# Weight sums and norm rows to ScalarE, a new order in the first attention slots, and part of the loading issued from GpSimd

**Profile.** The page is one execution under the profiler, slowest core; times in us unless marked ns, Lnnn a source line. Parts: engine busy times, 40 slices in busy tenths (PEclk is TensorE's granted clock), DMA queues, the critical chain, the costliest instruction groups (busy, mean ns, idle before and its releaser), DMA issues.

```text
span 151.9 us, 3827 instructions
## 1 busy us (share of the span) xinstructions
PE 144.1 (95%) x1427; PEld 123.7 (81%) x1427; DVE 102.9 (68%) x260; ACT 78.0 (51%) x176; POOL 74.3 (49%) x111
## 2 busy tenths in 40 slices
PE   6989989869999999999999999999999999999893
PEld 2458959758988989989877988988889988989792
DVE  0569985799857768769746675767577478649721
ACT  0687588615546455454637334443447977159200
POOL 3307462799210899997999967115510133010000
PEclk9999999999999999999999999999999999999999
DMA  4999747899996698733333100210011100030011
GB/s 112 356 307 360 262 124 180 305 231 231 223 212 146 202 259 200 262 132 132 131 130 136 59 0 0 63 35 15 15 30 30 35 2 0 4 101 35 0 69 69
DMA packets 11882, 19.73 MB, mean 130 GB/s; under 512 B 1972, under 2 KB 8820, under 8 KB 11608
## 3 DMA queue, kind: packets, MB, share of 16 engines
q1 hardware_dynamic: 11128, 18.53, 42.9%
q10 hardware_dynamic: 704, 0.90, 2.1%
q0 software_dynamic: 32, 0.07, 0.1%
HBM read 12.15 MB, written 0.92 MB: 86 GB/s over the span
## 4 chain that ended last, share of the span: by engine, by line
PE 71%; DVE 13%; DMA 4%; ACT 4%; issue 3%; POOL 2%; SPq 1%; ACTq 0%; DVEq 0%
PE bank L1069 12%; PE bank L1085 10%; PE bank L1161 7%; PE bank L1351 7%; PE bank L1308 7%; PE bank L1199 5%; DMA wk_s<-wk 4%; PE bank L1369 4%; PE bank L1188 4%; PE bank L1362 3%; DVE nmax L849 3%; PE bank L1177 3%; PE bank L1207 2%; POOL part_s L410 2%; PE bank L1297 2%
## 5 line engine op out<-in xcount | busy, mean ns | idle before, releaser
L557 ACT ACTIVATE pt_s<-bank 112x448 f32<-112x448 f32 x32 | 16.5, 542 | 15.8 <-PE bank L1188 15.7
L849 DVE TENSOR_REDUCE nmax<-bank 112x4 f32<-112x448 f32 x32 | 18.3, 615 | 0.4 <-PE bank L1177 0.4
L456 POOL TENSOR_TENSOR x_s<-x_s,b_s 112x256 f32<-112x256 f32 x8 | 5.8, 728 | 21.7 <-DVE x_s L927 16.2
L371 POOL TENSOR_SCALAR low_s<-w_s,thr 128x512 f32<-128x512 f32 x8 | 12.6, 1581 | 5.3 <-DMA k_st<-part_s 5.3
L689 DVE BATCH_NORM_STATS2 stats<-x_s 112x6 f32<-112x256 f32 x24 | 9.6, 422 | 6.1 <-DMA x_s<-x 5.6
L372 POOL TENSOR_SCALAR w_s<-w_s,thr 128x512 f32<-128x512 f32 x8 | 12.6, 1571 | 0.0
L410 POOL TENSOR_TENSOR part_s<-rest_s,part_s 128x448 bf16<-128x448 f32 x8 | 8.3, 1038 | 8.3 <-ACT part_s L479 8.3
L1161 PE MATMUL bank<-k_st,q_st 96*112 96x112 bf16 x128 | 11.9, 215 | 0.4 <-issue 0.4
L1308 PE MATMUL bank<-p2t_s,ctx_r 125*128 125x112 f32 x96 | 12.0, 275 | 0.0
L1161 PE MATMUL bank<-q_st,k_st 96*112 96x112 bf16 x128 | 11.9, 215 | 0.0
L1188 PE MATMUL bank<-ms_s,sel_s 128*112 128x112 bf16 x128 | 11.9, 215 | 0.0
(11 more groups left out here) (138 smaller groups left out, 366.0 us busy)
## 6 DMA issues: line engine op xcount, KB each, us to landing
ctx_t<-ctx_cols SPq DMA_DIRECT2D x4, 750.0 KB, 17.8
ctx_r<-ctx_rows SPq DMA_DIRECT2D x4, 750.0 KB
w_s<-w_t SPq DMA_DIRECT2D x2, 1024.0 KB, 8.4
q_st<-part_s SPq DMA_DIRECT2D x12, 112.0 KB, 4.1
k_st<-part_s SPq DMA_DIRECT2D x12, 112.0 KB, 3.6
q_st<-part_s SPq DMA_DIRECT2D x6, 224.0 KB, 5.6
k_st<-part_s SPq DMA_DIRECT2D x6, 224.0 KB, 7.2
x_s<-x SPq DMA_DIRECT2D x2, 448.0 KB, 6.5
```

The source lines that it names most:

```text
L371: pool.tensor_scalar(low_s[:, c % 2, :], wf[:, sl], thr[:, 2, i:i + 1], None, ALU.is_lt).then_inc(low_ok, 1)
L557: act.activation(pt_s[:, g, :, :], banks[2 + g % 2][0:S, 0:GH * S].rearrange("p (h s) -> p h s", h=GH), ACT.Exp, scale=DH ** -0.5).then_in ...
L849: dve.tensor_reduce(nmax[:, b % 2, GH * g:GH * g + GH], banks[score_bank(b, g)][0:S, 0:GH * S].rearrange("p (h s) -> p h s", h=GH), AX.X, ...
```

**Old kernel.**

| | before |
| --- | --- |
| median of three runs | 154.06 us (153.93 to 156.06) |
| the profiled execution | 153.75 us |
| its span in the trace | 151.9 us |
| TensorE busy | 144.1 us (95%) |
| VectorE busy | 102.9 us (68%) |
| ScalarE busy | 78.0 us (51%) |
| GpSimd busy | 74.3 us (49%) |
| granted TensorE clock | full in all 40 slices |
| chain that ended last | TensorE 71%, VectorE 13%, DMA 4%, ScalarE 4%, GpSimd 2% |

**Task.**

```python
def _ternary(w):
    scale = jnp.maximum(jnp.mean(jnp.abs(w)), 1e-08)
    w_t = jnp.clip(jnp.round(w / scale), -1.0, 1.0)
    return w + jax.lax.stop_gradient(w_t - w)

x = x + attn(layernorm(x))            # qkv = x @ w_qkv + b_qkv; softmax(q k / 4 + mask) v; @ w_out + b_out
x = x + xattn(layernorm(x), ctx, ctx) # q Wq, ctx Wk, ctx Wv; softmax with the mask of the key rows
h = gelu(layernorm(x) @ ternary(W1).T + b1)   # W1 is (1024, 256)
x = x + h @ ternary(W2).T + b2                # W2 is (256, 1024)
```

**Patch.**

- VectorE keeps two of the four half sums of the feed-forward weights, the first half of W1 and the second half of W2. The other two go to ScalarE, as an absolute value with an accumulated sum, after its last `second_part` and ahead of the shift of batch 0 and the two weight casts.
- Normalised rows of batches 4 and 5 are made by ScalarE.
- Orders up to slot 1 change: ScalarE copies the second half's columns (`rows_out(1)`) ahead of the last `second_part` of that half; VectorE adds the value biases in another order, some of them between the remainders.
- TensorE adds the weight sums in slot 1 and no longer in slot 2, and in each slot turns the shift after both groups of values and no longer between them.
- GpSimd issues the load of W2 and three of the copies of the second unit, ahead of `third_part` 4 to 7; before, SP issued these. It makes ternary the second half of W2 first, then W1, then the rest of W2, and waits for the copies after two pieces.

```diff
+POOL_COPIES = 3
+
...
+        def wait_stacks(eng, unit):
+
+            by_pool = POOL_COPIES if unit == 1 else 0
+            eng.wait_ge(qk_ld[unit], 16 * (2 * COPIES - by_pool))
+            if by_pool:
+                eng.wait_ge(qk_pool, 16 * by_pool)
+
...
         V_BANK = (4, 5, 2, 3, 4, 5, 7, 5)
-        V_FREE = (0, 0, 0, 0, 1, 2, 0, 6)
+        V_ORDER = (2, 0, 3, 1, 4, 5, 6, 7)
+        V_FREE = (0, 0, 0, 0, 2, 4, 0, 6)
...
         POOL_LOW = (2, 4)
+        TERNARY = ((1, 2), (1, 3), (0, 0), (0, 1), (0, 2), (0, 3), (1, 0), (1, 1))
+        W1_TERNARY, ALL_TERNARY = 6, 8
...
                 sp.dma_start(dst[:], src).then_inc(ld_c, 16)
-            def ffn_weights(i):
-                w, src = ((w1_s, w1_t), (w2_s, w2_t))[i]
-                sp.dma_start(w[:].rearrange("p a b -> p (a b)"), src).then_inc(ld_w[i], 16)
-
...
-            ffn_weights(0)
+            sp.dma_start(w1_s[:].rearrange("p a b -> p (a b)"), w1_t).then_inc(ld_w[0], 16)
             for unit in range(len(UNITS)):
                 for side, j in ((0, 0), (0, 1), (1, 0), (0, 2), (1, 1), (1, 2)):
-                    stack(unit, side, j)
-                if unit == 0:
-                    ffn_weights(1)
+                    if (unit, side, j) != (1, 1, 0):
+                        stack(unit, side, j)
...
-            for of in qk_ld:
-                sp.wait_ge(of, 32 * COPIES)
+            for unit in range(len(UNITS)):
+                wait_stacks(sp, unit)
             sp.wait_ge(vp_ok, B)
             for c in range(4):
                 ctx_cols_load(c)
                 ctx_rows_load(c)
-            sp.wait_ge(tern_ok, KD * F // TC)
+            sp.wait_ge(tern_ok, W1_TERNARY)
...
-            def ternary(i):
-
-                pool.wait_ge(thr_ok, 2)
+            def ternary(n):
+
+                i, c = TERNARY[n]
-                for c in range(KD * F // TC):
-                    n = KD * F // TC * i + c
-                    sl = slice(TC * c, TC * c + TC)
-                    after(pool, tern_ok, n - 1)
-                    pool.tensor_scalar(low_s[:, c % 2, :], wf[:, sl], thr[:, 2, i:i + 1], None, ALU.is_lt).then_inc(low_ok, 1)
-                    pool.tensor_scalar(wf[:, sl], wf[:, sl], thr[:, 1, i:i + 1], None, ALU.is_gt).then_inc(low_ok, 1)
-                    pool.wait_ge(low_ok, 2 * n + 2)
-                    pool.tensor_tensor(tf[:, sl], wf[:, sl], low_s[:, c % 2, :], ALU.subtract).then_inc(tern_ok, 1)
+                sl = slice(TC * c, TC * c + TC)
+                after(pool, tern_ok, n - 1)
+                pool.tensor_scalar(low_s[:, n % 2, :], wf[:, sl], thr[:, 2, i:i + 1], None, ALU.is_lt).then_inc(low_ok, 1)
+                pool.tensor_scalar(wf[:, sl], wf[:, sl], thr[:, 1, i:i + 1], None, ALU.is_gt).then_inc(low_ok, 1)
+                pool.wait_ge(low_ok, 2 * n + 2)
+                pool.tensor_tensor(tf[:, sl], wf[:, sl], low_s[:, n % 2, :], ALU.subtract).then_inc(tern_ok, 1)
...
                 third_part(n)
+            pool.dma_start(w2_s[:].rearrange("p a b -> p (a b)"), w2_t).then_inc(ld_w[1], 16)
+            pool.wait_ge(p1_ok, 4)
+            for c in range(POOL_COPIES):
+                pool.dma_start(k_st0[c:QK:COPIES, 1].rearrange("p h t -> p (h t)"),
+                               part0_s[:, 1, 0, 1].rearrange("p k t -> p (k t)")).then_inc(qk_pool, 16)
             for n in range(4, 8):
                 third_part(n)
             pool.wait_ge(xnp_ok, 2 * KD)
             pool.memset(ones_s[:], 1.0).then_inc(ones_ok, 1)
             pool.wait_ge(ld_c, 16 * 4)
-            pool.wait_ge(xn_ok, B - 2)
-            pool.wait_ge(mid_ok, 2)
+            pool.wait_ge(xn_ok, B - HB)
+            pool.wait_ge(xna_ok, HB)
...
                 pool.tensor_scalar(thr[:, j, :], thr[:, 0, :], c, None, ALU.mult).then_inc(thr_ok, 1)
-            for of in qk_ld:
-                pool.wait_ge(of, 32 * COPIES)
-            ternary(0)
+            pool.wait_ge(thr_ok, 2)
+            for n in range(2):
+                ternary(n)
+            for unit in range(len(UNITS)):
+                wait_stacks(pool, unit)
+            for n in range(2, 4):
+                ternary(n)
             inverse_root(1, 0)
-            ternary(1)
+            for n in range(4, len(TERNARY)):
+                ternary(n)
...
                 act.copy(wh_s[:, blk, :, cols], wqkv_s[:, blk, :, cols]).then_inc(wh_ok, 1)
+
+            def shift_out(b):
+                act.wait_ge(mt_ok, b + 1)
+                after(act, st_p, NG * (b - 1))
+                act.wait_ge(ld_s, 64)
+                act.copy(ms_s[0:NH, b % 2, :], shift_bank(b)).then_inc(hi_ok, 1)
...
             deviation(1)
-            for n in range(1, 4):
-                first_part(n)
-                second_part(n - 1)
+            first_part(1)
+            second_part(0)
+            first_part(2)
+            act.wait_ge(away_ok, 2)
+            for b in range(HB, HB + 2):
+                act.activation(xn_s[:, b, :], x_s[:, b, :], ACT.Identity, bias=root[:, 0, 2, b:b + 1],
+                               scale=root[:, 0, 3, b:b + 1]).then_inc(xna_ok, 1)
+            second_part(1)
+            first_part(3)
+            second_part(2)
+            rows_out(1)
             second_part(3)
-            rows_out(1)
...
             second_part(7)
+            for i, kk in ((0, 1), (1, 0)):
+                act.wait_ge(ld_w[i], 16)
+                w = (w1_s, w2_s)[i][:].rearrange("p a b -> p (a b)")
+                n = KD * F // 2
+                act.activation(low_s[:, i, :].bitcast(BF16), w[:, n * kk:n * kk + n], ACT.Abs,
+                               accum_out=wsum[:, i, kk:kk + 1]).then_inc(wsa_ok, 1)
+            shift_out(0)
             act.wait_ge(ld_wx, 32)
             act.copy(wout_h[:], wout_s[:]).then_inc(woh_ok, 1)
             act.copy(wvt_h[:], wvt_s[:]).then_inc(woh_ok, 1)
-
-            def shift_out(b):
-                act.wait_ge(mt_ok, b + 1)
-                after(act, st_p, NG * (b - 1))
-                act.wait_ge(ld_s, 64)
-                act.copy(ms_s[0:NH, b % 2, :], shift_bank(b)).then_inc(hi_ok, 1)
...
                     heads_out(b - 2)
-                shift_out(b)
+                if b >= 1:
+                    shift_out(b)
...
                 dve.wait_ge(begin_ok, done + 4)
+                if h:
+                    dve.scalar_tensor_tensor(root[:, 0, 2, cols], mv[:, 0, cols, 0], -1.0, root[:, 0, 3, cols],
+                                             ALU.mult, ALU.mult).then_inc(away_ok, 1)
...
             root_end(1)
-            normalize(xn_s[:, 4, :], 0, 4, xn_ok)
-            normalize(xn_s[:, 5, :], 0, 5, xn_ok)
             remainder(1)
             normalize(xn_s[:, 6, :], 0, 6, xn_ok)
             normalize(xn_s[:, 7, :], 0, 7, xn_ok)
             remainder(2)
+            add_value_bias(2)
+            add_value_bias(0)
             remainder(3)
-            for b in range(HB):
-                add_value_bias(b)
+            add_value_bias(3)
             rows_low(1)
+            add_value_bias(1)
             weight_sum(0, 0)
             for n in range(4, 8):
                 remainder(n)
-            weight_sum(0, 1)
...
                 row_max(b, 1)
-                if b == 1:
-                    weight_sum(1, 0)
+                if b == 2:
+                    weight_totals()
...
                     heads_low(b - 2)
-                if b == 2:
-                    weight_totals()
...
             dve.wait_ge(xnp_ok, 4)
-            dve.wait_ge(tern_ok, 2 * KD * F // TC)
+            dve.wait_ge(tern_ok, ALL_TERNARY)
...
                     for i in range(HB):
-                        if first + h == 0:
-                            pe.wait_ge(*((xn_ok, i + 1), (xna_ok, i - 1))[i // 2])
+                        if first:
+                            pe.wait_ge(xn_ok, first + HB * h + i - 3)
+                        elif i // 2 == h:
+                            pe.wait_ge(xn_ok, HB // 2 * h + i % 2 + 1)
                         else:
-                            pe.wait_ge(xn_ok, first + HB * h + i - 1)
+                            pe.wait_ge(xna_ok, HB // 2 * h + i % 2 + 1)
...
                 if 4 <= n < 6:
-                    pe.wait_ge(v_ok, n - 1)
+                    pe.wait_ge(v_ok, V_ORDER.index(n - 2) + 1)
...
-                pe.wait_ge(ws_ok, 4)
+                pe.wait_ge(ws_ok, 2)
+                pe.wait_ge(wsa_ok, 2)
...
                     value_rows(B - 1)
-                if b == 2:
+                if b == 1:
                     weight_sums()
-                shift_to_columns(b)
                 if b >= 1:
                     values(b - 1, 1)
+                shift_to_columns(b)
...
                 if b in (0, 2, HB):
-                    pe.wait_ge(qk_ld[b // 2], 32 * COPIES)
+                    wait_stacks(pe, b // 2)
...
             weighted_context(B - 2)
-            pe.wait_ge(tern_ok, KD * F // TC)
+            pe.wait_ge(tern_ok, W1_TERNARY)
...
```

(8 more changed lines are left out.)

**Effect.** The kernel now needs 2.7% more time.

The changed kernel took 157.98 us (median of four; 157.79 to 159.60) against 154.36 us before (median of four): the two medians are 2.3% apart, and the ratio from the runs is 1.0269, with a 95% interval of 1.0222 to 1.0316. It became slower by 2.2 to 3.2% where about 1.0 us (0.6%) faster was forecast, and the time lies above the range. The profiled execution took 158.12 us with a span of 156.3 us (before 151.9 us).

What follows compares the result with a forecast made beforehand. Handing on between engines bounds the kernel until slot 2, then a nearly always busy TensorE. In sum 1.5 - 0.9 + 0.2, with 0.2 us for smaller waits: about 1.0 us faster, 153.1 us, between 151.8 and 154.4.

Steps and rivals of the forecast that it cites:

- the danger: Before slot 2: W2 landing at 34 us would delay ScalarE's sum and batch 0's shift, giving about 154.8 us.
- the 31 us assumed: Load of W2: issued near 22 us beside the copies, it should land about 31 us.
- forecast 1.2 to 1.9 us: Start of slot 1: estimated 1.2 to 1.9 us earlier than before the change.
- the forecast one: Path to slot 1: VectorE's 1.21 us weight sum and most of the 0.69 us columns wait leave it.
- the 0.69 us for the columns: Before slot 1: TensorE's idle time for ScalarE's copy of the columns, most of which should go.
- the remaining sum: Slot 1: TensorE waits for VectorE's 1.21 us sum behind the last row maximum, costing about 0.9 us.
- The shift behind both value groups: In the slots: moving the shift there costs nothing where TensorE is full; given no size.
- the weight sums that slot 2 no longer adds: Slot 2: without this adding on TensorE, it gains some 0.2 us.

**Why the prediction was wrong.**

**The main cause** is the earlier load of W2. Its 1024 KB, issued from GpSimd at 22.0 us, were under way until about 29.2 us, beside the last copies of the first unit, which SP issued between 22.6 and 24.6 us. Between 23 and 26 us SP's queue moved 0.07 MB, where before the change it moved 0.54 MB in this stretch. The last copy landed 8.0 us after its issue, where before the change it took 2.3 us. TensorE, which had finished its projections at about 27.4 us, waited 4.73 us for it, and slot 0 started at 32.10 us instead of 28.08 us. With W2 alone moved to GpSimd in the kernel before, the time was 158.32 us (ratio 1.0271); with W2 alone moved back in the changed kernel it was 152.96 us (0.991). So this one line accounts for the loss, and the rest of the change is a gain of 0.9% (0.5 to 1.3%).

**Nearly half of the price is the clock.** TensorE's granted clock fell to half during the idle 4.7 us and stayed there for most of slot 0, so that the stretch from slot 0 to slot 1 took 6.42 us. With 22 matmuls whose results nobody uses put into the wait the clock stayed full, the same stretch took 3.95 us, and the kernel took 155.54 us. By the ratios to the kernel before, 1.0269 as changed, 1.0109 with TensorE kept busy and 0.991 with W2 back on SP, some 1.6% (2.5 us) is the clock and 2.0% (3.1 us) the later copies themselves.

**The step that failed.** The prediction did name the load of W2 as the danger, but asked only when W2 would land and who waits for it: ScalarE's sum and the shift of batch 0. In the changed kernel this did not happen; W2 landed at 29.2 us, earlier than the 31 us assumed, and the sum ran without a wait. What was left out is what W2 does to others on its way. The first unit's copies had no term in the sum. They were not on the chain that ended last before the change: the last of them landed at about 26.4 us, and TensorE came to slot 0 at 28.08 us, 1.7 us later. In the changed kernel they cost TensorE 4.73 us of idle time and, by the clock that fell in it, about 2.5 us more. The trace before had a warning: at 22 to 24 us, the stretch into which the load was moved, the DMA engines had a share of 0.64 without it.

**Another queue does the same.** Issued from ScalarE's queue, at 20.6 us, W2 left the last copy 7.3 us to its landing, and the kernel took 157.61 us. The Trainium skill says, in "DMA: Bandwidth & Descriptors", section "Issuing engines are not separate DMA queues", that transfers run on the same 16 DMA engines and interleave, whichever engine started them. The runs agree: SP's queue moved 0.07 MB between 23 and 26 us beside W2 from GpSimd and 0.06 MB beside W2 from ScalarE, against 0.54 MB with W2 behind the copies on their own queue. Moving a load to another queue saves an issue on SP; here the load also lost its place behind the copies and started 2.8 us or more earlier (22.0 and 20.6 us instead of 24.8 us). Which of the two matters was not told apart: no run issued W2 from another queue as late as SP had.

**What held, and for which reason.** With W2 back on SP slot 1 started 1.77 us earlier than before (31.96 instead of 33.73 us; forecast 1.2 to 1.9 us). The way was not quite the forecast one. The first matmul of the second half started 0.84 us earlier in the changed kernel, as expected from the 0.69 us for the columns, but slot 0 gained nothing by it even with W2 back: it started at 28.05 us instead of 28.08 us, because TensorE waited 0.79 us for the same copies. The gain arose inside slot 0, which took 3.91 us instead of 5.65 us, mostly because TensorE no longer had its waits of 0.83 us for the value biases and 0.67 us for the row maxima from VectorE. TensorE then waited 0.92 us in slot 1 for the remaining sum (forecast 0.9 us).

**A term that was mis-sized.** The shift behind both value groups was said to cost nothing, and had no term in the sum. It brings 0.19 us a slot (5.71 instead of 5.90 us), over slots 2 to 7 about 1.1 us, and is most of the 1.4 us that the changed kernel wins back from slot 2 on; the forecast had 0.2 us there, for the weight sums that slot 2 no longer adds. With the shift put back between the groups and W2 on SP the ratio to the kernel before was 0.9984 (0.9953 to 1.0015) against 0.991 with the shift behind, a difference of about 1.1 us.

**Where it nearly agrees, by luck.** The forecast of 153.1 us is close to the 152.96 us of the kernel with W2 back on SP, but its terms are not. Slot 1 grew by 1.35 us (6.04 instead of 4.69 us) and not by 0.9 us, so slot 2 started only 0.42 us earlier than before; the later slots gave more than thought; and in the profiled execution TensorE stood idle for 0.92 us in slot 3, for a reason that the profile does not show. The misses nearly cancel.

**What stays open.** The three copies on GpSimd may have a smaller share in the delay. In the profiled executions with W2 early, the last three copies of the first unit took 7.1 to 8.0 us to land with the three on GpSimd and 6.1 to 6.8 us without; with W2 on SP, 3.3 to 4.0 us with them, where the kernel before, without them, had 2.2 to 2.3 us. What that costs in time is not known: with the three back on SP and W2 still on GpSimd, TensorE waited 3.23 us, but the two executions took 154.47 and 157.68 us. It is also not shown what held the last copy after W2 had landed: 2.7 us with W2 from GpSimd, about 4.5 us with W2 from ScalarE. Copies that had not moved beside W2 and the three on GpSimd's queue both come into question. Why the shift between two groups of values costs 0.19 us was not tried; the timeline shows only that the next group starts 0.20 us after a shift that stands between, and the projection 0.04 us after one that stands behind.

**What to carry to other kernels.**

Ask of a large load that is issued earlier or from another queue what it will be under way beside, not only when it lands: here small copies that TensorE waited for landed in 8.0 us instead of 2.3 us, and with the load issued behind them on their own queue they landed in 2.2 to 4.0 us. When the wait falls on TensorE, add what its clock costs in the matmuls after it. A copy that does not appear on the chain that ended last can be just short of it: read its issue and landing, and the DMA share of the stretch, before something is put beside it.

**What the runs showed of the hardware.**

The last 112 KB copies of the first unit landed in 2.2 to 2.3 us in the kernel before, with W2 behind them on their queue, in 3.3 to 4.0 us in the changed kernel with W2 put back there, and in 6.1 to 8.0 us with its 1024 KB beside them, from GpSimd's queue or ScalarE's. An absolute value with its sum over 128x1024 takes ScalarE 1.05 us and 0.19 us for reading the sum out, VectorE 1.21 us: the move changes the engine and hardly the length. GpSimd spends about 0.55 us on each DMA that it issues (0.58 us for W2, 1.66 us for the three copies), and its idle time there held all four, so that its next `third_part` was not held up: it waited 0.47 us more for ScalarE.
